# Max passes of a graph network: gathers of bucket ends behind a count of finished tiles, and two steps to a load request

### What does this kernel compute?

```python
def step(f, _):
    up = jnp.maximum(f[edge_dst] - f[edge_src], 0.0) * sqrt_w
    inf_norm = jax.ops.segment_max(up, edge_src, num_segments=n)
    inf_norm = jnp.maximum(inf_norm, 0.0)
    return (f + inf_norm, None)
out, _ = jax.lax.scan(step, signal, None, length=itr)   # itr = 10
```

### What was edited?

A gather of bucket end n, counted in the order of the walk, now also waits for a count of finished tiles. Destination rows and source one-hots are loaded for two steps by one request, into two buffers of two steps each instead of three of one.

```diff
+PACE_LAG = 6
+
+def paced_tiles(n):
+    return min(TILES, math.ceil((n * STEPS1 / BUCKETS + PACE_LAG) * QUADS))
...
-            index_rows = [sb(f"dst_rows{i}", [P, CHUNK], I16, own) for i in range(3)]
-            source = [sb(f"source{i}", [P, CHUNK], BF16, own) for i in range(3)]
+            index_rows = [sb(f"dst_rows{i}", [P, 2, CHUNK], I16, own) for i in range(2)]
+            source = [sb(f"source{i}", [P, 2, CHUNK], BF16, own) for i in range(2)]
...
-            def load_index(sp, k, index_in):
-                sp.dma_start(index_rows[k % 3][:, :], step_row(step_dst_dram, k % STEPS1)).then_inc(index_in[k % 3], 16)
-            def load_source(sp, k, source_in):
-                sp.dma_start(source[k % 3][:, :], source_dram[k]).then_inc(source_in[k % 3], 16)
+            PAIRS1 = STEPS1 // 2
+
+            def load_index(sp, j, index_in):
+                of_pair = step_dst_dram[j % PAIRS1 * 2:j % PAIRS1 * 2 + 2].rearrange("k q s -> (k q s)")
+                sp.dma_start(index_rows[j % 2][:, :, :].rearrange("p k s -> p (k s)"), of_pair.partition_broadcast(P)).then_inc(index_in[j % 2], 16)
+            def load_source(sp, j, source_in):
+                sp.dma_start(source[j % 2][:, :, :], source_dram[2 * j:2 * j + 2].rearrange("k p s -> p k s")).then_inc(source_in[j % 2], 16)
...
                     def _(sp):
...
-                        for k in range(AHEAD, AHEAD + 3):
-                            load_index(sp, k, index_in)
+                        for j in (1, 2):
+                            load_index(sp, j, index_in)
                         for k in range(STEPS1 + 2):
-                            if k + 2 < STEPS1:
-                                if k:
+                            j, late = divmod(k, 2)
+                            if not late and j + 1 < PAIRS1:
+                                if j:
                                     sp.wait_ge(tile_done, k * QUADS)
-                                load_source(sp, k + 2, source_in)
-                            if AHEAD + 3 <= k + 3 < STEPS1 + AHEAD:
+                                load_source(sp, j + 1, source_in)
+                            if late and j + 2 <= PAIRS1 and j >= 1:
                                 sp.wait_ge(hot_ready, (k - AHEAD + 1) * DST_BLOCKS)
-                                load_index(sp, k + 3, index_in)
+                                load_index(sp, j + 2, index_in)
...
                     def _(pool):
-                        for i in BUCKET_ORDER:
+                        for n, i in enumerate(BUCKET_ORDER):
+                            pool.wait_ge(tile_done, paced_tiles(n))
                             steps_of = pool.value_load(bucket_steps[0:1, i:i + 1], min_val=1, max_val=STEPS1)
                             pool.wait_ge(landed, steps_of)
```

More of the change, by code:

```diff
@@ L19 @@
+import math
 from contextlib import ExitStack, contextmanager
@@ L1289, in program, with index_loads, source_loads @@
             AHEAD = 2
-            def load_index(sp, k, index_in):
-                sp.dma_start(index_rows[k % 3][:, :], step_row(step_dst_dram, k % STEPS1)).then_inc(index_in[k % 3], 16)
-            def index_loads(k):
-                return len([j for j in range(AHEAD, k + 1) if j % 3 == k % 3])
-            def load_source(sp, k, source_in):
-                sp.dma_start(source[k % 3][:, :], source_dram[k]).then_inc(source_in[k % 3], 16)
+            PAIRS1 = STEPS1 // 2
+            def load_index(sp, j, index_in):
+                of_pair = step_dst_dram[j % PAIRS1 * 2:j % PAIRS1 * 2 + 2].rearrange("k q s -> (k q s)")
+                sp.dma_start(index_rows[j % 2][:, :, :].rearrange("p k s -> p (k s)"), of_pair.partition_broadcast(P)).then_inc(index_in[j % 2], 16)
+            def index_loads(j):
+                return len([i for i in range(1, j + 1) if i % 2 == j % 2])
+            def load_source(sp, j, source_in):
+                sp.dma_start(source[j % 2][:, :, :], source_dram[2 * j:2 * j + 2].rearrange("k p s -> p k s")).then_inc(source_in[j % 2], 16)
+            def source_loads(j):
+                return len([i for i in range(1, j + 1) if i % 2 == j % 2])
             def load_factor(sp, k, factor_in):
@@ L1303, in make_hot @@
             def make_hot(k, b, hot_ready):
-                nc.vector.tensor_scalar(hot[k % 2][b][:, :], index_rows[k % 3][:, :], node_f[:, b:b + 1], None, ALU.is_equal).then_inc(hot_ready, 1)
+                nc.vector.tensor_scalar(hot[k % 2][b][:, :], index_rows[k // 2 % 2][:, k % 2, :], node_f[:, b:b + 1], None, ALU.is_equal).then_inc(hot_ready, 1)
             def loads_before(k):
                 return k // 3 + (0 if k % 3 < AHEAD else 1)
-            with phase("index_in0", "index_in1", "index_in2", "source_in0", "source_in1", "factor_in0", "factor_in1", "hot_ready",
+            with phase("index_in0", "index_in1", "source_in0", "source_in1", "factor_in0", "factor_in1", "hot_ready",
                        "lane_ready", "vec") as (
-                    block, index_in0, index_in1, index_in2, source_in0, source_in1, factor_in0, factor_in1, hot_ready, lane_ready, vec):
-                index_in = (index_in0, index_in1, index_in2)
+                    block, index_in0, index_in1, source_in0, source_in1, factor_in0, factor_in1, hot_ready, lane_ready, vec):
+                index_in = (index_in0, index_in1)
                 @block.gpsimd
@@ L1320, in _ @@
                 def _(sp):
+                    load_index(sp, PAIRS1, index_in)
+                    load_source(sp, 0, (source_in0, source_in1))
                     for k in range(AHEAD):
-                        load_index(sp, STEPS1 + k, index_in)
-                    for k in range(AHEAD):
-                        load_source(sp, k, (source_in0, source_in1))
                         load_factor(sp, k, (factor_in0, factor_in1))
-                    for sem in (source_in0, source_in1, factor_in0, factor_in1):
+                    for sem in (source_in0, factor_in0, factor_in1):
                         sp.wait_ge(sem, 16)
@@ L1334, in _ @@
                         link(nc.vector.tensor_scalar(pick[:, q, :], pick[:, 0, :], float(q * D + D - 1), None, ALU.is_equal))
+                    dve.wait_ge(index_in[PAIRS1 % 2], 16)
                     for k in range(STEPS1, STEPS1 + AHEAD):
-                        dve.wait_ge(index_in[k % 3], 16)
                         for b in range(DST_BLOCKS):
@@ L1340, in program @@
             with nc.Fori(0, 10):
-                with phase("vec", "index_in0", "index_in1", "index_in2", "source_in0", "source_in1", "source_in2", "factor_in0", "factor_in1", "factor_in2",
+                with phase("vec", "index_in0", "index_in1", "source_in0", "source_in1", "factor_in0", "factor_in1", "factor_in2",
                            "hot_ready", "tile_done", "tile_moved", "sum_done", "risen_ready", "best_ready", "turned_ready",
                            "stored0", "stored1", "stored2", "landed", "complete", "picked", "ends_in0", "ends_in1", "ends_in2", "ends_in3", "ends_in4") as (
-                        block, vec, index_in0, index_in1, index_in2, source_in0, source_in1, source_in2, factor_in0, factor_in1, factor_in2,
+                        block, vec, index_in0, index_in1, source_in0, source_in1, factor_in0, factor_in1, factor_in2,
                         hot_ready, tile_done, tile_moved, sum_done, risen_ready, best_ready, turned_ready,
                         stored0, stored1, stored2, landed, complete, picked, ends_in0, ends_in1, ends_in2, ends_in3, ends_in4):
-                    index_in, source_in = (index_in0, index_in1, index_in2), (source_in0, source_in1, source_in2)
+                    index_in, source_in = (index_in0, index_in1), (source_in0, source_in1)
                     factor_in, stored = (factor_in0, factor_in1, factor_in2), (stored0, stored1, stored2)
@@ L1377, in _ @@
                         sp.wait_ge(complete, BUCKETS)
+                        load_source(sp, 0, source_in)
                         for k in range(AHEAD):
-                            load_source(sp, k, source_in)
                             load_factor(sp, k, factor_in)
+                        sp.wait_ge(source_in[0], 16 * len(range(0, PAIRS1, 2)))
                         for i in range(AHEAD):
-                            sp.wait_ge(source_in[i], 16 * len(range(i, STEPS1, 3)))
                             sp.wait_ge(factor_in[i], 16 * len(range(i, STEPS1, 3)))
@@ L1436, in gather @@
                             if not q and k >= AHEAD:
-                                pe.wait_ge(source_in[k % 3], 16 * loads_before(k))
+                                pe.wait_ge(source_in[k // 2 % 2], 16 * source_loads(k // 2))
                             for j in range(SUBS):
                                 at = q * TILE + j * P
-                                last = nc.tensor.matmul(acc[n % 3][:, TILE + j * P:TILE + (j + 1) * P], blocks[DST_BLOCKS + j], source[k % 3][:, at:at + P],
```

(3 more changed lines are left out.)

### What does the profiler show before the change?

How to read it: one execution, slowest core, us unless ns; L and a number is a source line. 1 busy time by engine, 2 the same in 40 slices (tenths; PEclk the granted TensorE clock), 3 DMA queues, 4 the chain that set the end, 5 groups by cost and what they waited for, 6 DMA issues and landing times. The chain is left out here.

```text
span 9645.6 us, 139593 instructions
## 1 busy us (share of the span) xinstructions
PE 6273.8 (65%) x41922; PEld 3098.2 (32%) x41922; DVE 6440.4 (67%) x10345; ACT 3431.2 (36%) x4321; POOL 3064.4 (32%) x2943
## 2 busy tenths in 40 slices
PE   3100120028797879788797988797788989365565
PEld 2100120013343434343343434343344545222222
DVE  8864560017687778787787888787888989433333
ACT  0000000002255545455455555554544444132233
POOL 0047527740032323232332323233300000555553
PEclk9999985559998989898998999898999999677777
DMA  2000001028676667666676766676676767101100
GB/s 83 3 13 1 5 22 25 11 83 294 222 233 205 217 199 231 196 216 212 196 230 204 230 212 224 201 231 202 202 270 231 292 233 292 33 21 22 22 22 24
DMA packets 527099, 1462.21 MB, mean 152 GB/s; under 512 B 118865, under 2 KB 154361, under 8 KB 496390
## 3 DMA queue, kind: packets, MB, share of 16 engines
q1 hardware_dynamic: 275360, 1119.95, 34.4%
q10 hardware_dynamic: 157440, 298.89, 8.8%
q0 software_dynamic: 93568, 33.84, 2.8%
HBM read 1160.35 MB, written 292.22 MB: 151 GB/s over the span
## 5 line engine op out<-in xcount | busy, mean ns | idle before, releaser
L1429 PE MATMUL acc<-dst_hot,parts 128*128 128x512 bf16 x11600 | 3023.5, 388 | 605.8 <-issue 408.5
L1488 ACT ACTIVATE parts_out<-acc 96x1024 bf16<-96x1024 f32 x2320 | 2342.9, 1020 | 2033.1 <-PE acc L1440 1743.4
L1392 POOL DMA_INDIRECT group_best<-best_dram,best_row x1250 | 1363.5, 1091 | 3024.5 <-SPq L1356 2711.2
L1304 DVE TENSOR_SCALAR dst_hot<-dst_rows,node_f 128x2048 bf16<-128x2048 int16 x2910 | 2052.6, 740 | 257.9 <-PE acc L1440 190.5
L1429 PEld LDWEIGHTS acc<-dst_hot,parts 128*128 x11600 | 1056.0, 98 | 1892.8 <-issue 816.9
L914 POOL DMA_INDIRECT gathered<-table_dram,source_index x719 | 730.3, 1016 | 1795.7 <-POOLq L158 1294.9
L309 POOL DMA_INDIRECT got<-edges_dram,record_index x928 | 940.5, 1013 | 860.1 <-DVEq L777 548.9
L1440 PE MATMUL acc<-source,parts 128*128 128x128 bf16 x9280 | 924.3, 223 | 6.7 <-issue 4.0
L1440 PEld LDWEIGHTS acc<-source,parts 128*128 x9280 | 642.9, 99 | 637.5 <-issue 366.0
L1511 DVE SCALAR_TENSOR_TENSOR risen<-rise,factor 128x512 f32<-128x512 f32 x580 | 401.0, 691 | 511.7 <-PE rise L1452 268.5
L1517 DVE TENSOR_TENSOR_SCAN best<-joined,best,risen 128x512 f32<-128x512 uint8 x570 | 728.6, 1278 | 0.7
(11 more groups left out here) (376 smaller groups left out, 7986.3 us busy)
## 6 DMA issues: line engine op xcount, KB each, us to landing
dst_rows<-step_dst_dram SPq DMA_DIRECT2D x582, 512.0 KB, 4.7
source<-source_dram SPq DMA_DIRECT2D x582, 512.0 KB, 8.0
dst_kept_in<-dst_hot_dram SPq DMA_DIRECT2D x174, 1280.0 KB, 5.7
best_dram<-best_out ACTq DMA_DIRECT2D x580, 256.0 KB
factor<-step_weight_dram ACTq DMA_DIRECT2D x560, 256.0 KB
sources<-source_dram SPq DMA_DIRECT2D x174, 512.0 KB, 6.6
dst_hot_dram<-dst_kept SPq DMA_DIRECT2D x58, 1280.0 KB
src_rows<-step_src_dram SPq DMA_DIRECT2D x58, 512.0 KB
```

What stands on the lines that cost most here:

```text
L1304: nc.vector.tensor_scalar(hot[k % 2][b][:, :], index_rows[k % 3][:, :], node_f[:, b:b + 1], None, ALU.is_equal).then_inc(hot_ready, 1)
L1392: pool.indirect_dma_start(group_best[:, g, h, :], None, best_dram, bass.IndirectOffsetOnAxis(ap=best_row[:, i:i + 1], axis=0)).then_inc(en ...
L1429: nc.tensor.matmul(acc[n % 3][:, 0:TILE], blocks[b], hot[k % 2][b][:, q * TILE:(q + 1) * TILE], start=(b == 0), stop=(b == DST_BLOCKS - 1))
L1488: act.activation(moved[n % (2 * QUADS)][:, :], acc[n % 3][0:SPLIT, :], ACT.Copy).then_inc(tile_moved, 1)
```

### What were the times without the change?

| | |
|---|---|
| kernel before, median of 3 runs | 8545.18 us (8525.2 to 8548.21) |
| span of the profiled execution | 9645.6 us |
| that execution's own time | not among the recorded times |
| PE, DVE, ACT, POOL busy | 65%, 67%, 36%, 32% of the span |
| ten max passes in the profile | about 2600 to 7030 us |
| first eviction of two neighbouring passes | 3036.6 and 3485.5 us |

### Faster or slower?

Change in run time: -0.3%.

The changed kernel took 8510.24 us (median of 5 runs, 8507.8 to 8519.43) against 8545.18 us before: a ratio of 0.997, with a 95% interval of 0.9959 to 0.9981 (the two medians alone would give 0.996). Measured once more beside the experiments (12 runs), the medians were 8520.15 against 8535.13 us and the ratio was 0.9983 (0.9972 to 0.9993). So the gain is small, 15 to 35 us, and not the 130 us of the forecast.

What follows compares the result with a forecast made beforehand. The prediction took each max pass as a 58-step pipeline with TensorE, VectorE and ScalarE's evictions close together. From 8545 us it took 130 us of remote waits and nothing else, giving 8415 us, between 8250 and 8570.

Steps and rivals of the forecast that it cites:

- 60% of the remote waits, 130 us: Before ScalarE's evictions in the max passes: pacing the gathers takes away 60% of 215.2 us of remote waits, 130 us.
- excess of some 50 us a pass: Per max pass: about 405 us taken against about 350 for 58 undisturbed steps; the change can touch this excess.
- the pace spreads the gathers: GpSimd's gathers in a pass: bucket n waits for n x 0.464 + 6 steps, about one gather each 2.8 us.
- The paired loads count zero: Loads for two steps by one request: same bytes moved, counted as zero, with 3 MB queued at pass start as risk.
- the strongest way to the other side: 1 MB requests land late, TensorE stalls some 1 us at each of 29 pairs, loses its clock: about 290 us, time 8700.
- At the end of a pass I count nothing: At the end of a pass: gathers wait for late landings as before, so no gain is counted there.

### Why was the prediction wrong?

The main cause: the forecast took 130 us off for stalls that an ordinary execution of the kernel does not have, and the pace found nothing else to remove. With the pace alone the kernel took 8531.6 against 8530.3 us, a ratio of 0.9998 (0.9989 to 1.0007). The gain of 15 to 35 us comes from the paired loads: alone, without the pace, they measured 0.9983 (0.9973 to 0.9993), and measured a second time the whole change gave 0.9983 (0.9972 to 0.9993) too. The time fell, as forecast, but for another reason than the one given: the forecast counted the paired loads at zero. And 8510 us lies within the stated 8250 to 8570 only because that range reaches past the time before.

**"60% of the remote waits, 130 us" was the step that failed.** ScalarE's evictions waited 215 us for a remote releaser in the profile before, and a wait of 6.2 us fell into a run of thirteen gathers; the forecast read the one as caused by the other, and took 60% of them off without a row for the share. That profile spanned 9645.6 us while the timed runs took 8545, and the page said so at its top. The same page had remote waits in layers that the change does not touch, 707 us before ScalarE's L1200 and 600 us before VectorE's L2115. In that execution nearly all of them, 268 of 275, did stand beside gathers of GpSimd, so that the forecast saw a real coincidence; it took it for what every execution pays. Profiled again, the unchanged kernel spanned 8513.0 us, had no such wait at all, no step over 8.6 us where the first profile showed 17.3, and took 361.6 us instead of 387 from the first to the last scan of a pass (a pass is one of the ten rounds of 58 steps; a scan is VectorE's running maximum, one in each step). The "excess of some 50 us a pass" over an undisturbed pitch of 6.0 us was in large part of that execution too: against a floor of 340 us (56 steps of 6.0 us and 4.4 us for the last one) the first profile has 47 us more on average over the ten passes, the second 21. What disturbed that execution is not known from these runs, and whether a pace would help in such an execution was not measured.

**That the pace spreads the gathers was right, and is worth nothing.** GpSimd waited 1636 us for the tile count after the change and 462 us for landed steps, instead of 2443 us for landed steps. But the gathers cost time at either spacing. With the first 106 of the 125 gathers of each pass left out, the kernel took 8426 against 8535 us, 0.1 us for each gather gone on average, and VectorE's waits for destination rows fell from 133 to 76 us and for factors from 83 to 45. Spreading leaves all of them in place.

**"The paired loads count zero" was near, with the strongest way to the other side half come true.** The 1 MB source requests did come late: TensorE waited 145 us for them, 205 times, 0.7 us each, in 290 pairs, where it had waited 0.4 us before. The forecast feared 290 us from 1 us at each pair. It gave a 1 MB request two steps, 12 us, but that is the slack that the 512 KB request had already, issued at the start of one step for the step after the next; the change doubled the size and not the slack. From a request to its first use it was 9.7 us on average after the change and 10.9 before. The late sources did not show in the time, because waits changed place: VectorE's 133 us for destination rows fell to 3 (18 in a second profile of the changed kernel) and its wait for factors from 83 to 30, while its wait for TensorE's differences rose from 149 to 364. From the first to the last scan a pass took 363.6 us after the change and 361.6 before, which is within the scatter between passes. TensorE also kept its clock: in the pass from 2360 to 2720 us the granted clock is 1.00, as in the kernel before over 2369 to 2729 us (core and stretch, us, then busy us and instructions by engine, granted clock, DMA share, GB/s; the kernel before first, in its second profile).

```profile
2369.00:2729.00 360.00, 345.10 (x2436) 161.20 (x2478) 324.80 (x447) 230.20 (x226) 126.85 (x110) 1.00 0.75 247
```

```profile
2360.00:2720.00 360.00, 344.37 (x2478) 160.89 (x2477) 324.03 (x447) 229.31 (x225) 126.97 (x110) 1.00 0.74 245
```

At 1.00 the clock stands at its upper level, 2.4 GHz, and the waits of 0.7 us did not bring it down. In five stretches of the next five passes after the change it is 0.99 to 1.00.

**"At the end of a pass I count nothing" missed the place of the gain.** The stretch from a pass's last scan to the next one's first fell from 53.0 to 51.3 us, ten times 1.7 us or 17 us, about the size of the gain; it is the only part of a pass that is shorter in each profile with paired loads. Half of it is the landing of the last gather: the rows are added 5.7 us after its end instead of 6.6. This landing is held up by the loads for the next pass, which SyncE issues about 4 us ahead of the last gather. With those loads issued at the end of the steps instead, in the kernel before and with nothing else changed, the rows were added 2.5 us after it and the kernel took 8494 against 8535 us, ratio 0.9943 (0.993 to 0.9957): moving one wait behind those loads gave more than the whole change. By the Trainium skill, page "DMA: Bandwidth & Descriptors", section "Issuing engines are not separate DMA queues", transfers started by different engines run on the same 16 DMA engines and interleave. This case agrees: the gather that GpSimd starts lands later when SyncE's loads go out just ahead of it, with 6.6 against 2.5 us. Why one 1 MB source request in place of two requests of 512 KB delays the last gather by 0.9 us less was not isolated, nor was the other half of the shorter boundary.

### What carries over to other kernels?

Compare the span of a profile with the timed runs before reading a stall off it; if it is 13% longer, as here (9645.6 against 8545 us), take another profile, or forecast only from what other stretches confirm. A wait that stands beside a suspect in one execution is not yet a cost of the others. Here the gathers in the background cost time by being there, not by coming in runs, so that moving them gained nothing; the gain lay in a transfer whose landing everybody waited for. When a request is made larger, count again how long before its first use it can go out. At the boundary of a loop, look which requests stand in front of the last transfer that everybody waits for, and issue those that do not depend on it earlier.

### What did the runs show of the hardware?

- 1060 indirect gathers of 128 rows, running beside loads with the DMA engines 75% busy, cost 108 us of kernel time, and the busy share without them, over a pass, was 0.75 as well. VectorE's waits for the loads beside them were 95 us shorter without them.
- One execution of an unchanged program ran with waits for a remote releaser of up to 10.9 us, 215 us on ScalarE and 212 us on VectorE, in the passes, and 2748 us over all engines and layers. Of its 275 such waits 268 stood beside indirect gathers of GpSimd (one ran during the wait or in the 3 us ahead of it), and a layer of 1196 us without gathers was not longer than in the second profile. The seven other profiles, of this kernel and its variants, had none.
- A 1 MB source request issued at 2893.62 us was first used at 2902.89 us, 9.3 us later and after a wait of 0.7, though two steps are 12 us. SyncE issued it only 3.7 us after the running pair's first source matmul at 2889.91 us. Over the 360 us from 2780 to 3140 us SyncE waited 6.5 us for a source buffer to come free and 323.3 us for landed stores, as this row shows (waiter <- releaser: us in total, times, longest), so that its loads went out behind the stores that it counts:

```profile
SPq L1369 <- DMA best_dram<-best_out: 323.3, 56, 10.2
```

- The same loads for the next pass, 1.5 MB in four requests, put off the use of a stream's last gather to 6.6 us after its end when they went out 4 us ahead of it, and to 2.5 us when they went out 17 to 18 us ahead.
